# Loop bounds read as a pair number, earlier parameter gathers, reordered first loads and a later low half of the table, in a graph attention kernel

### What does this kernel compute?

```
h = relu(layernorm(x))                    # x: 8192 x 256, float32
h = h @ W1 + b1
e = leaky_relu((h @ a1)[:, None] + (h @ a2)[None, :] + b2, 0.2)
attention = softmax(where(adj > 0, e, -1e12), axis=1)   # adj: 8192 x 8192, int32
out = x + elu(attention @ h)
```

### Which lines change?

There are four parts. (1) VectorE computes the number of whole PLUS pairs of tiles, stores it as an integer, and TensorE and VectorE read it as the end of one loop and the start of the next, in place of loops over all pairs with nested conditions; VectorE's third loop, for MINUS pairs, goes and these pairs are done by `pair`. (2) GpSimd gathers a tile's parameters ahead of its adjacency rows. (3) The weights and constants are loaded from SyncE's queue, between the first parts of `x`, in place of ScalarE's; VectorE takes the products of the weights ahead of the statistics of part 1; GpSimd makes `pick` and what follows it after these products. (4) The LOW halves of groups 0 and 1, made while rows are sorted, and of groups 2 to 5 are made after the sort, all six ahead of the first mask.

```diff
@@ constants @@
+        def plus_pairs(eng, least):
+            return eng.value_load(pairs_i[0:1, least:least + 1], min_val=0, max_val=(PAIRS, PAIRS - STEPS // 2)[least])
@@ SyncE @@
             load_part(0)
-            for u in range(1, GROUPS):
+            sp.dma_start(w1_sb[:, :, 0:F], ...)
+            sp.dma_start(a_bc[:, 0, :], ...)
+            sp.dma_start(a_bc[:, 1, :], ...)
+            load_part(1)
+            load_part(2)
+            sp.dma_start(b_bc[:, 0:F], ...)
+            sp.dma_start(b2_bc[:, :], ...)
+            for u in range(3, GROUPS):
                 load_part(u)
@@ GpSimd @@
             done(nc.gpsimd.memset(work[:, 4896:5152], 1.0))
+            pool.wait_ge(s_w, 1)
             for g in range(QUADS):
...
                     set_out(T, b, with_x, with_out[b], G)
+                    parameters(T, b)
                     load_adj(T, b)
-                    parameters(T, b)
@@ VectorE @@
-            statistics(1)
             dve.wait_ge(s_weights, 48)
             put(attend(0, 0, w1_sb[:, 0, 0:F], w1_sb[:, 0, F:F + 1]))
...
             attend(3, 1, w1_sb[:, 1, 0:F], w1_sb[:, 1, F + 1:F + 2]).then_inc(s_w, 1)
+            statistics(1)
+            statistics(2)
             dve.wait_ge(s_const, 32)
...
-            statistics(2)
...
             for j in range(SORT):
                 rows_to_slots(j)
-                if j == 1:
-                    plus_low(0)
...
+            put(nc.vector.tensor_scalar(pairs_f[:, 0:1], full2[:, 0:1], 0.5, -0.25, ALU.mult, ALU.add))
...
+            link(nc.vector.tensor_scalar(pairs_f[:, 1:2], pairs_f[:, 0:1], ROUND, -ROUND, ALU.add, ALU.add))
+            put(nc.vector.tensor_copy(pairs_i[:, 0:1], pairs_f[:, 1:2]))
+            link(nc.vector.tensor_scalar(pairs_i[:, 1:2], pairs_f[:, 1:2], -float(STEPS // 2), 0.0, ALU.add, ALU.max))
             dve.sem_inc(s_lists, 1)
-            plus_low(1)
...
             lists = list_ends(dve)
-            plus_low(2)
-            plus_low(3)
+            plus_end = plus_pairs(dve, 1)
+            for j in range(6):
+                plus_low(j)
...
                     if g < QUADS - 1:
-                        plus_low(4 + g)
-                for j in range(7, STEPS):
+                        plus_low(6 + g)
+                for j in range(9, STEPS):
                     plus_low(j)
...
-            with dve.Fori(STEPS // 8, PAIRS // 4) as A:
-                with dve.If(A * 8 + 1 < lists[0]):
-                    with dve.Fori(0, 4) as i:
-                        with dve.If((A * 4 + i) * 2 + 1 < lists[0]):
-                            single_pair(A * 4 + i, plus_sum)
-            with dve.Fori(STEPS // 8, PAIRS // 4) as A:
-                with dve.If((lists[0] < A * 8 + 8) & (A * 8 < lists[1] + 2)):
-                    with dve.Fori(0, 4) as i:
-                        with dve.If((lists[0] < (A * 4 + i) * 2 + 2) & ((A * 4 + i) * 2 < lists[1] + 2)):
-                            pair(A * 4 + i)
-            with dve.Fori(STEPS // 8, PAIRS // 4) as A:
-                with dve.If(lists[1] + 1 < A * 8 + 6):
-                    with dve.Fori(0, 4) as i:
-                        with dve.If(lists[1] + 1 < (A * 4 + i) * 2):
-                            single_pair(A * 4 + i, minus_sum)
+            with dve.If(0 < plus_end):
+                with dve.Fori(0, plus_end) as i:
+                    single_pair(i + STEPS // 2, plus_sum)
+            with dve.If(plus_end < PAIRS - STEPS // 2):
+                with dve.Fori(plus_end, PAIRS - STEPS // 2) as i:
+                    pair(i + STEPS // 2)
@@ TensorE @@
+            plus_end = plus_pairs(pe, 0)
...
-            with pe.Fori(0, PAIRS // 4) as A:
-                with pe.If(A * 8 + 1 < lists[0]):
-                    with pe.Fori(0, 4) as i:
-                        with pe.If((A * 4 + i) * 2 + 1 < lists[0]):
-                            even_plus((A * 4 + i) * 2)
-                            odd_plus((A * 4 + i) * 2 + 1)
-            with pe.Fori(0, PAIRS // 4) as A:
-                with pe.If(lists[0] < A * 8 + 8):
-                    with pe.Fori(0, 4) as i:
-                        with pe.If(lists[0] < (A * 4 + i) * 2 + 2):
-                            even((A * 4 + i) * 2)
-                            odd((A * 4 + i) * 2 + 1)
+            with pe.If(0 < plus_end):
+                with pe.Fori(0, plus_end) as G:
+                    even_plus(G * 2)
+                    odd_plus(G * 2 + 1)
+            with pe.If(plus_end < PAIRS):
+                with pe.Fori(plus_end, PAIRS) as G:
+                    even(G * 2)
+                    odd(G * 2 + 1)
```

More of the change, by code:

```diff
@@ L209, in adjacency_attention @@
         ends_i = sb("ends_i", [P, 2], I32)
+        pairs_i = sb("pairs_i", [P, 2], I32)
+        pairs_f = sb("pairs_f", [P, 2], F32)
         psi_in = sb("psi_in", [P, 2, QUADS], F32)
@@ L337, in _ @@
             load_part(0)
-            for u in range(1, GROUPS):
+            sp.dma_start(w1_sb[:, :, 0:F], w1.rearrange("(a k) f -> k a f", a=KK)).then_inc(s_weights, 16)
+            sp.dma_start(a_bc[:, 0, :], a1.rearrange("(o f) -> o f", o=1).broadcast_to((P, F))).then_inc(s_weights, 16)
+            sp.dma_start(a_bc[:, 1, :], a2.rearrange("(o f) -> o f", o=1).broadcast_to((P, F))).then_inc(s_weights, 16)
+            load_part(1)
+            load_part(2)
+            sp.dma_start(b_bc[:, 0:F], b1.rearrange("(o f) -> o f", o=1).broadcast_to((P, F))).then_inc(s_const, 16)
+            sp.dma_start(b2_bc[:, :], b2.rearrange("(o f) -> o f", o=1).broadcast_to((P, 1))).then_inc(s_const, 16)
+            for u in range(3, GROUPS):
                 load_part(u)
@@ L495, in _ @@
             nc.scalar.activation(flag[:, :], eps_col[:, :], ACT.Sqrt)
[L496 to L500, removed]
             def deviation(u):
@@ L1016, in _ @@
             with dve.If(lists[0] < STEPS):
-                for j in range(4, STEPS):
+                for j in range(6, STEPS):
                     plus_low(j)
```

### What did one profiled run look like?

The page is one execution under the profiler, slowest core; times in us unless marked ns, Lnnn a source line. Parts: engine busy times, 40 slices in busy tenths (PEclk is TensorE's granted clock), DMA queues, the critical chain, the costliest instruction groups (busy, mean ns, idle before and its releaser), DMA issues.

```text
span 1136.4 us, 25843 instructions
## 1 busy us (share of the span) xinstructions
PE 1047.1 (92%) x9067; PEld 920.5 (81%) x9067; DVE 799.9 (70%) x1343; ACT 228.3 (20%) x536; POOL 698.1 (61%) x684
## 2 busy tenths in 40 slices
PE   7994379999999999999999999999999985988997
PEld 6873368888888888888888888888888874767886
DVE  7868768887778777666666666666766643789753
ACT  5768642222222100000000000000000000000101
POOL 5660447776765667766666667666766643665741
PEclk8995689999999999999999999999999998889999
DMA  9500978888887888988888888888888851442860
GB/s 212 107 0 0 321 252 318 338 337 334 319 316 278 345 320 314 319 312 315 321 310 315 328 309 316 320 318 315 324 309 324 308 204 70 154 152 75 294 267 25
DMA packets 54270, 295.88 MB, mean 260 GB/s; under 512 B 8160, under 2 KB 17248, under 8 KB 21344
## 3 DMA queue, kind: packets, MB, share of 16 engines
q0 software_dynamic: 43488, 285.25, 68.1%
q1 hardware_dynamic: 9904, 9.64, 4.0%
q10 hardware_dynamic: 848, 0.66, 0.2%
HBM read 286.92 MB, written 8.59 MB: 260 GB/s over the span
## 4 chain that ended last, share of the span: by engine, by line
PE 76%; DVE 9%; issue 8%; POOL 2%; DMA 2%; DVEq 1%; ACT 1%; SPq 0%; POOLq 0%; ACTq 0%
PE acc L1153 70%; PE acc L1094 5%; DVE work L860 2%; DVE work L852 1%; PE acc L1086 1%; DVE work L857 1%; POOL adj_ring L417 1%; DVE work L887 1%; DVE tables L790 1%; DMA adj_ring<-in_adj,adj_idx_now 1%; POOL psi_in L428 1%; DMA tables<-in_x 0%; ACT scaled L541 0%; DMA gamma_in<-gamma_tbl,gamma_idx 0%; DVE work L780 0%
## 5 line engine op out<-in xcount | busy, mean ns | idle before, releaser
L1153 PE MATMUL acc<-tables,work 128*128 128x257 f16 x8576 | 955.9, 275 | 50.1 <-DVE work L887 36.4
L1153 PEld LDWEIGHTS acc<-tables,work 128*128 128x128 fp8e4 x8576 | 844.3, 99 | 161.8 <-issue 50.7
L417 POOL DMA_INDIRECT adj_ring<-in_adj,adj_idx_now x248 | 346.2, 1396 | 217.6 <-issue 75.7
L860 DVE TENSOR_SCALAR work<-adj_ring 128x2048 fp8e4<-128x2048 int32 x244 | 334.3, 1391 | 77.2 <-issue 54.3
L887 DVE STREAM_TRANSPOSE work<-work 128x512 uint32<-128x512 uint32 x268 | 187.5, 701 | 115.0 <-PE acc L1153 114.6
L448 POOL DMA_INDIRECT out<-late,out_idx_now x64 | 157.9, 2466 | 116.9 <-DVE late L929 109.1
L590 ACT ACTIVATE late<-late,rden 128x256 f32<-128x256 f32 x64 | 32.5, 508 | 533.1 <-DVE late L917 533.1
L582 ACT ACTIVATE late<-acc 128x257 f32<-128x257 f32 x64 | 24.5, 383 | 320.5 <-PE acc L1153 320.4
L442 POOL DMA_INDIRECT late<-in_x,x_idx_now x64 | 62.6, 978 | 29.0 <-issue 28.0
L925 DVE SCALAR_TENSOR_TENSOR late<-late 128x256 f32<-128x256 f32 x64 | 27.2, 425 | 65.6 <-ACT late L591 65.6
L1094 PE MATMUL acc<-adj_ring 128*128 128x258 f32 x256 | 68.1, 390 | 1.4 <-DVE adj_ring L683 1.4
(11 more groups left out here) (155 smaller groups left out, 411.0 us busy)
## 6 DMA issues: line engine op xcount, KB each, us to landing
tables<-in_x SPq DMA_DIRECT2D x24, 256.0 KB, 10.9
adj_ring<-in_adj,adj_idx_now POOLq DMA_INDIRECT x248, 9.0
tables<-in_x SPq DMA_DIRECT2D x12, 128.0 KB, 4.9
tau<-tau_tbl SPq DMA_DIRECT2D x4, 256.0 KB, 9.2
late<-in_x,x_idx_now POOLq DMA_INDIRECT x64, 8.3
out<-late,out_idx_now POOLq DMA_INDIRECT x64, 6.1
tables<-in_x SPq DMA_DIRECT2D x8, 64.0 KB, 3.7
adj_ring<-in_w ACTq DMA_DIRECT2D x1, 256.0 KB, 3.3
```

What stands on the lines that cost most here:

```text
L417: nc.gpsimd.indirect_dma_start(adj_ring[:, g, :], None, adj_rows, bass.IndirectOffsetOnAxis(ap=rows, axis=0))\
L860: nc.vector.tensor_scalar(dst, src, 0, None, ALU.is_gt, saturate=False).then_inc(s_last, 1)
L1153: last = nc.tensor.matmul(acc[b][where][a][:, 0:FD], turned[:, slot_, m % PB, :, m // PB], tables[:, c, m, a, 0:FD], start=(m == 0), stop= ...
```

### How long did it take before?

| | before |
|---|---|
| median of the timed runs | 1149.37 us |
| the profiled execution's own time | 1138.07 us |
| its span on the core | 1136.4 us |
| PE busy | 1047.1 us, 92% |
| DVE busy | 799.9 us, 70% |
| POOL busy | 698.1 us, 61% |
| ACT busy | 228.3 us, 20% |
| PE busy from 20 to 85 us (projection) | 63.68 of 65 us |
| PE busy from 85 to 112 us (ranks and sort) | 12.24 of 27 us |
| PE busy from 112 to 156 us (first tile, tables) | 17.18 of 44 us |
| PE busy from 156 to 930 us | 773.99 of 774 us |
| PE busy from 930 to 990 us | 39.50 of 60 us |
| PE busy from 1050 to 1110 us | 57.84 of 60 us |

### What did the forecast say?

The prediction took TensorE to bound the kernel from 156 to 930 us, with gains only at the border, mixed tiles and start: 10 + 7 + 2 = 19 us off 1149.4, about 1130 us, 8 times in 10 between 1122 and 1141.

### Faster or slower?

New time over old: 0.9729, so faster.

The kernel took 1114.88 us in the median of four runs (1114.66 to 1115.53), against 1148.62 us for the kernel before in the runs beside it (four, 1137.01 to 1150.03). The ratio is 0.9729, with a 95% interval of 0.9665 to 0.9792. The kernel before spreads widely: in 24 later runs it took 1137.41 to 1149.6 us, with a median of 1140.45, and in two more groups of seven the medians were 1147.79 and 1146.72. Of these 38 executions 19 took under 1141 us and 19 over 1146, so its median depends on how many of either kind were drawn. Its profiled execution (1138.07 us) is one of the short ones. The kernel after stays within 0.9 us: it is some 24 us shorter than the short executions (near 1139 us), and some 33 us shorter than the long ones (near 1148).

A forecast was written before the change was run, and what follows sets the result against it.

The forecast's parts named there:

- The stop at the border: TensorE's 12.53 us ahead of its second loop, read as walking skipped passes; 2.5 us left for two branches, 10 us won.
- The mixed tiles: After the PLUS tiles: parameters gathered ahead of the adjacency rows end VectorE's waits; 7 of 9.6 us expected back.
- The feared delay by a gather waited for ahead of the rows: At the mixed tiles: such a gather may hold a later load, so 7 and not all 9.6 us were expected.
- The start: Ahead of the first tile: low halves moved out of the sort and first loads reordered, together 2 us won.
- The low halves: Around the first mask: mask moves by under 1 us, last LOW half (146.94 us) comes about 1 us earlier.
- the prediction's slower case: ScalarE and first tiles some 7 us behind, 12.53 us stay, MINUS pairs cost more: about 1154 us; slower by over 0.2%: 0.04.
- The first loads: At the kernel's start: the changed first loads were put at 1 us won.

### Why was the prediction wrong?

The main cause of the gain is that TensorE no longer stands ahead of its second loop. It stood there 12.53 us in an execution of 1138.07 us, and 21.81 and 22.38 us in executions of 1147.92 and 1152.0 us; after the change it does not stand at all. With TensorE's loops alone replaced in the kernel before it took 1130.64 us against 1140.45, and with TensorE's second nest alone put back into the kernel after 1128.72 against 1114.88. The direction was forecast, 1130 us with a range from 1122; the measured 1114.88 us lie below it.

- **The stop at the border: right cause, wrong size.** The prediction took the 12.53 us for a walk over some twelve skipped conditions (they are eight), left 2.5 us for two branches, and subtracted 10 us from 1149.4. This is the step that failed most. The row came from an execution of 1138.07 us, the total from runs near 1149, and in those the same stop is 9 to 10 us longer (21.81 and 22.38 us). The spread of 1147.88 to 1150.03 us beside a profiled 1138.07 was in sight, and the prediction did not ask about it. Nor are 2.5 us left (none); no row had given them. The clock adds to it: after the stop the next 128 matmuls took 15.82 us, with a granted clock of 0.61 of 2.4 GHz in the first 4 us, and 14.1 us in the steady stretch. In the traces of 1138.07 and 1115.53 us the stage with the border shrank from 804.7 to 791.3 us, 13.4 us; from the execution of 1147.92 us it is 22.5, where 10 had been forecast.
- **The mixed tiles: right cause, too small.** A mixed tile needs both tables and parameters of its own; there are three, tiles 57 to 59. Forecast were 7 us from gathering their parameters ahead of the rows. The stage from tile 56 to the last matmul shrank from 167.3 to 156.1 us, 11.2 us. The idle time that the prediction had counted, 9.6 us between 990 and 1050 us, fell to 2.95, so 6.65 us came back and this part was nearly right. Left out were the 2.16 us of idle TensorE behind it, which went too, and the lower clock after each stop: the same 1280 matmuls behind tile 56 are busy 2.4 us less. With the gathers alone moved the stage took 158.6 us, so 8.7 us are theirs (medians: 1132.52 against 1140.45, 7.9). About 2 us more go with VectorE's third nest, ahead of the last MINUS pair: with VectorE's loops alone replaced the stage took 165.2 us for 167.3. The feared delay by a gather waited for ahead of the rows is there: VectorE waits 6.40 us for the rows of the first mixed tile, which costs nothing as its next transpose waits for TensorE anyway, and 1.69 us for those of the third, ahead of the 2.95 us of idle TensorE that are left.
- **The start: wrong.** Forecast were 2 us won; tile 1 starts 1.4 us later (157.4 for 156.0; in the two long executions of the kernel before it started at 156.8 and 158.5, so the loss is within the scatter, and the gain did not come). The low halves (the LOW parts of the PLUS table, which VectorE makes) were judged too low: with them alone put back the kernel after takes 1118.72 us, so they are worth 3.8 us and not 1, as six of them fill a gap of 4.00 us in which VectorE is otherwise idle ahead of the first mask. ScalarE does wait 9.4 us for the first of them. In the prediction's slower case such a wait held the first tiles back by some 7 us, but tile 1 is only 1.4 us later. The first loads, put at 1 us without a row, show no gain beyond the scatter: the first matmul of the sort starts at 96.0 to 97.75 us in six traces with the old order (median 96.8), and at 95.75 to 98.75 us in five with the new (median 96.2). No run moved them alone. What was not forecast is a stop that comes with VectorE's new loops: 2.8 to 3.6 us between the first mask and its transpose in all five traces with them, none there in the six without. With VectorE's nests put back into the kernel after, tile 1 starts at 153.5 us, 2.6 us before the 156.0: without that stop the forecast gain would have been there.
- **VectorE's loops.** The prediction gave them nothing. Alone they did nothing clear of the spread (1144.59 against 1140.45 us, ratio 0.9998, 0.996 to 1.0036); their old nests put back into the kernel after cost up to 3.8 us. VectorE's own walk, 13.1 to 13.7 us long, was hidden behind TensorE's, and the second longest wait shows once the longest is gone.

The sum in the traces: 13.4 + 11.2 - 1.4 = 23.2 us, which is the difference of the last matmuls (1127.9 and 1104.7 us); the spans differ by 22.6. From the long execution of 1147.92 us the same sum is 22.5 + 11.1 - 0.6 = 33.0 us, and the measured medians differ by 33.7. So about 10 us of these are the long executions of the kernel before.

Why skipping costs so much: the second nest alone skips seven passes of its outer loop, each over the code of a whole pair of tiles, and TensorE stands 10.66 us, 1.5 us for a pass. The stops go with loads of instructions. Queue 8, whose count moves with TensorE's loops and not with VectorE's, made 10 loads in every trace without a long stop, 12 where it was 10.66 and 12.53 us, and 15 where it was 17.09 us and more. The Trainium skill, "Advanced Engine Details and Errata", section "Control Flow Timing", gives about 108 ns for a compare-and-branch. Seven of them would be 0.8 us by an estimate from that page, and the trace has 10.66. The Trainium skill, "Runtime: NRT & Kernel Launch", section "Instruction fetch mechanics", says that instructions come in blocks of 16 KiB, and that a taken branch whose target is not at hand forces a fetch of its page. The counts of queue 8, and its 0.20 MB in 12 loads, agree with this; queue 14, whose count moves with VectorE's loops (18 with the nests, 17 without), has 0.15 MB in 18 loads, 8.3 KB each, and does not. It is the count that is shown, and not that each load is what a stop waits for.

Why one execution of the kernel before makes 12 loads and another 15 stays open: the second nest alone brought a stop of 10.66 us and a spread of 0.4 us, the first alone no stop, and only both together have the two lengths. The stops of VectorE at the first mask look alike, but no run took them apart.

### What carries over to other kernels?

A loop over everything with a condition inside is not free where the condition is false: seven skipped passes over long bodies cost TensorE 10.66 us. A loop with a bound read from memory has no such passes, and the reading took TensorE 0.40 us, in a time when it waited for VectorE anyway. Idle time for which the profile names no cause ("issue"), just where one loop ends and the next begins, is the sign of it. Look for the same on the other engines, for it may show as soon as the first is mended: VectorE's 13.4 us did so when its nests were put back. And before a time read from a profile is subtracted from a total, see that both come from executions of the same length.

### What did the runs show that was not expected?

- The same program has stops of 12.5 or about 22 us at one place, with 12 or 15 loads of instructions, and so executions near 1138 or near 1149 us. The granted clock of the whole is nearly the same (0.958 in the short one, 0.955 and 0.950 in the two long).
- Work put into the stop of VectorE ahead of its first mask cost nothing here: with two low halves there VectorE was idle 4.00 us, with six not at all, and the first mask came no later (120.29 us for 121.00).
- With VectorE's new loops, which run after tile 15, a stop of 2.8 to 3.6 us appears in the first tile, between its first mask and transpose, and neither of these two was changed. Its cause is not shown.
